# A decoder block on eight cores: block 1's norm and query product ahead of the first softmax tile, and the fourth bank of scores shifted by GpSimd

**Trace summary.** The page is one execution under the profiler, slowest core; times in us unless marked ns, Lnnn a source line. Parts: engine busy times, 40 slices in busy tenths (PEclk is TensorE's granted clock), DMA queues, the critical chain, the costliest instruction groups (busy, mean ns, idle before and its releaser), DMA issues.

```text
span 109.6 us, 3103 instructions; the slowest of 8 cores (105.6 to 109.6 us)
## 1 busy us (share of the span) xinstructions
PE 83.5 (76%) x1316; PEld 72.6 (66%) x1316; DVE 79.0 (72%) x131; ACT 58.6 (53%) x106; POOL 30.9 (28%) x38
## 2 busy tenths in 40 slices
PE   0069979999999936645799968993799865999900
PEld 0069969998967825525399767873699754999800
DVE  3948999964914773779999499699666287469781
ACT  4242275999999983183248635507696802056000
POOL 8600380699960005040000000000009038200340
PEclk9999999999999999999558999999999998599985
DMA  0998899700089100000000000000000000000022
GB/s 21 239 233 277 249 307 326 276 24 0 6 230 318 46 6 0 0 0 0 6 0 0 6 0 6 0 6 0 0 6 0 6 0 0 0 0 0 0 96 96
DMA packets 7324, 7.63 MB, mean 70 GB/s; under 512 B 1680, under 2 KB 6416, under 8 KB 7312
## 3 DMA queue, kind: packets, MB, share of 16 engines
q1 hardware_dynamic: 7040, 7.19, 21.4%
q10 hardware_dynamic: 272, 0.26, 0.9%
HBM read 6.92 MB, written 0.52 MB: 68 GB/s over the span
## 4 chain that ended last, share of the span: by engine, by line
PE 54%; DVE 25%; issue 5%; ACT 5%; DMA 5%; POOL 2%; POOLq 1%; DVEq 0%; ACTq 0%
PE pair L290 8%; PE pair L424 6%; PE big L290 6%; PE big L455 5%; PE big L277 5%; PE pair L277 5%; DMA heads_a<-in_wqk 5%; DVE heads_a L993 4%; DVE e_max L982 4%; PE pair L471 4%; PE pair L547 3%; PE pair L490 3%; PE pair L496 2%; PE big L344 2%; PE pair L375 2%
## 5 line engine op out<-in xcount | busy, mean ns | idle before, releaser
L747 ACT ACTIVATE heads_b<-pair 128x512 f32<-128x512 f32 x16 | 8.7, 591 | 7.8 <-PE pair L471 7.8
L1179 POOL TENSOR_TENSOR w_lo<-q_par,w_hi 128x512 fp32r<-128x512 f32 x2 | 2.6, 1291 | 32.8 <-ACT w_hi L625 32.7
L471 PE MATMUL pair<-ident,heads_a 128*128 128x128 f32 x64 | 9.5, 297 | 2.7 <-issue 2.7
L982 DVE TENSOR_REDUCE e_max<-big 128x16 f32<-128x1024 f32 x8 | 9.7, 1216 | 2.2 <-PE big L455 2.1
L471 PEld LDWEIGHTS pair<-ident,heads_a 128*128 128x128 f32 x64 | 7.6, 151 | 5.2 <-issue 5.2
L993 DVE TENSOR_TENSOR heads_a<-big,e_max 128x1024 f32<-128x1024 f32 x8 | 9.8, 1224 | 0.3
L547 PE MATMUL pair<-w2q,w_lo 128*128 128x256 f32 x32 | 9.6, 326 | 0.1
L547 PE MATMUL pair<-w2q,w_hi 128*128 128x256 f32 x32 | 9.1, 313 | 0.0
L290 PE MATMUL big<-T_hi,w_hi 128*128 128x256 f32 x8 | 2.5, 410 | 6.5 <-ACT w_hi L625 6.5
L547 PEld LDWEIGHTS pair<-w2q,w_lo 128*128 128x128 f32 x32 | 7.0, 219 | 0.4 <-DVE w_lo L1034 0.3
L277 PE MATMUL big<-T_lo,w1q 128*128 128x256 f32 x32 | 6.8, 295 | 0.5 <-DVE T_lo L876 0.5
(11 more groups left out here) (152 smaller groups left out, 245.6 us busy)
## 6 DMA issues: line engine op xcount, KB each, us to landing
w_raw<-in_w SPq DMA_DIRECT2D x2, 1024.0 KB, 8.5
xT_in<-in_xt SPq DMA_DIRECT2D x2, 256.0 KB, 5.0
decay<-in_c_decay SPq DMA_DIRECT2D x1, 512.0 KB, 8.3
cT_in<-in_ct SPq DMA_DIRECT2D x2, 256.0 KB, 6.2
x_in<-in_x SPq DMA_DIRECT2D x2, 256.0 KB, 8.4
out<-x_b SPq DMA_DIRECT2D x4, 128.0 KB, 1.8
heads_a<-in_wqk ACTq DMA_DIRECT2D x1, 256.0 KB, 4.9
heads_a<-in_wqk SPq DMA_DIRECT2D x1, 256.0 KB, 5.9
```

The source lines that it names most:

```text
L471: mm = eng.transpose(turn_bank[r % 2][:, q // 2, q % 2 * P:(q % 2 + 1) * P], flat[:, (4 * r + q) * P:(4 * r + q + 1) * P], ident[:, :])
L747: eng.activation(pT[i % 2][:, r, :, :, :].rearrange("p a b c -> p (a b c)"), turn_bank[r % 2].rearrange("p a b -> p (a b)"), ACT.Exp, scal ...
L982: eng.tensor_reduce(e_max[n][:, heads], score_rows(half), AX.X, ALU.max).then_inc(S["xm"], 1)
```

**Starting point.**

- median of 3 runs: 112.18 us (110.19 to 112.28)
- profiled execution, its own time: 111.59 us
- its span, slowest core: 109.6 us (cores 105.6 to 109.6)
- TensorE busy: 83.5 us (76%)
- VectorE busy: 79.0 us (72%)
- ScalarE busy: 58.6 us (53%)
- GpSimd busy: 30.9 us (28%)
- chain that ended last: TensorE 54%, VectorE 25%, ScalarE 5%

**Reference program.**

```python
x = _layernorm(x + retention(x))            # 16 heads, causal decay, head norm, gate
# cross attention: 32 query heads of 8 features, 8 groups of keys and values
score = jnp.einsum('bhqd,bhkd->bhqk', qh, kh) / math.sqrt(HEAD_DIM)
attn = jax.nn.softmax(score, axis=-1)
out = jnp.einsum('bhqk,bhkd->bhqd', attn, vh)
x = _layernorm(x + out @ Wfc.T + bfc)
# feed forward, weights made ternary in the kernel
scale = jnp.mean(jnp.abs(w)); w_q = jnp.sign(w) * (jnp.abs(w) >= scale * 0.7)
h = gelu(x @ w1_q.T + b1)                   # 256 -> 1024
x = _layernorm(x + h @ w2_q.T + b2)
```

**Modification.** It has four parts.

1. Softmax: VectorE still takes all maxima, but shifts banks 0 and 1 together and then bank 2 alone. ScalarE copies bank 3 to SBUF (`last_scores`), the second maximum waits for that copy, and GpSimd subtracts there (`last_shift`, semaphore `xe`). The next scores wait for VectorE's two shifts as before. `e_max` has a row for each tile.
2. Block 1: its transposes and its query product go ahead of the first softmax work, and so do its high and low parts on ScalarE and VectorE. ScalarE's list has `last_scores(0, 0)` ahead of the high part of block 1, and VectorE's list has the low part ahead of the first maximum.
3. Weights: both thresholds come from one matmul after the query product of block 1; the signs of the first weight move behind the keys, the absolute sums behind the first tile's exponentials, and the four ternary steps of VectorE lie elsewhere. The keys' second copy and the spread values are cut into halves, with other work between.
4. Feed forward: TensorE takes `prob_values(1, 1)` ahead of the first feed forward products and `cross_out(1)` between its second and third; the second norm's transposes of block 0 come after all shift transposes. The moments of the last norm of block 0 move ahead of the second block's splits.

```diff
@@ -152,7 +152,8 @@
         rstd = sb("rstd", [P, NB, 3, TP])
-        e_max = per_block("e_max", [P, XHEADS])
+        e_max = per_block("e_max", [P, TP, XHEADS])
+        s_last = [sb(f"s_last{n}", [P, XHEADS // 4, SEQ]) for n in range(2)]
         vx = sb("vx", [P, NB * TP * XG * XD])
@@ -188,7 +189,6 @@
         turn_bank, mix_bank, row_bank = banks[0], banks[1][1], banks[1][0]
-        mean_bank = [big[:, 3, 0, 0:1], row_bank[:, 0, 0:1]]
         key_bank = [banks[0][0], big[:, 1, :, :]]
@@ -197,7 +197,7 @@
             kx_ps kx_sb vx_ps vx_sb vd vbd
-            xs xm xd xt xp pv ln rd od o2 a2 st2 ag2 ep2 po2 x2d x2b x2T x2Th x2Tl
+            xs xc xm xd xe xt xp pv ln rd od o2 a2 st2 ag2 ep2 po2 x2d x2b x2T x2Th x2Tl
             f h hh hs hs_late hh1 hs1 fo a3 st3 ag3 ep3 po3 y3d""".split()
@@ -397,22 +397,19 @@
-            def weight_means(k):
+            def weight_means():
                 eng.wait_ge(S["w_zero"], 1)
-                eng.wait_ge(S["w_abs"], k + 1)
-                if k == 0:
-                    tile_done(eng, "rm", 1, 1)
-                else:
-                    done(eng, "qx", 1)
-                eng.matmul(mean_bank[k], all_mean[:, :], abs_sum[:, k:k + 1], start=True, stop=True)\
+                eng.wait_ge(S["w_abs"], 2)
+                done(eng, "qx", 1)
+                eng.matmul(row_bank[:, 0, 0:2], all_mean[:, :], abs_sum[:, :], start=True, stop=True)\
                    .then_inc(S["w_abs_all"], 1)
...
                 done(eng, "vx_sb", 0)
-                done(eng, "w_thr", 0)
+                tile_done(eng, "rm", 1, 1)
                 for s in range(2):
@@ -445,7 +442,7 @@
                     done(eng, "kx_sb", 1)
-                    eng.wait_ge(S["vbd"], 1)
+                    eng.wait_ge(S["vbd"], 2)
                 else:
@@ -461,7 +458,10 @@
                 landed(eng, "ident_in")
-                eng.wait_ge(S["xd"], 2 * i + r // 2 + 1)
+                if r == 3:
+                    eng.wait_ge(S["xe"], i + 1)
+                else:
+                    eng.wait_ge(S["xd"], 2 * i + r // 2 + 1)
                 if 4 * i + r >= 2:
@@ -502,7 +502,7 @@
                 if n == 0:
-                    done(eng, "w_thr", 1)
+                    done(eng, "w_thr", 0)
                 else:
@@ -568,25 +568,24 @@
             ctx_keys(1)
-            weight_means(0)
             variances(1)
...
             cross_queries(0)
+            x1_transposes(1)
             cross_scores(0, 0)
+            cross_queries(1)
             shift_transposes(0, 0, 0)
             shift_transposes(0, 0, 1)
-            x1_transposes(1)
             cross_scores(0, 1)
...
             shift_transposes(0, 0, 3)
-            cross_queries(1)
             prob_values(0, 0)
...
             shift_transposes(0, 1, 1)
-            weight_means(1)
+            weight_means()
             cross_scores(1, 0)
@@ -600,15 +599,15 @@
             shift_transposes(1, 1, 1)
-            x2_transposes(0)
             shift_transposes(1, 1, 2)
             shift_transposes(1, 1, 3)
+            x2_transposes(0)
+            prob_values(1, 1)
             feed_forward(0, 0)
             feed_forward(0, 1)
-            prob_values(1, 1)
+            cross_out(1)
             feed_forward(0, 2)
             feed_forward(0, 3)
-            cross_out(1)
             hidden_out(0, 0)
@@ -707,36 +706,45 @@
-            def cross_keys(n):
+            def cross_keys(n, half):
...
                 done(eng, "av", n)
-                for j in range(XJ):
+                for j in (2 * half, 2 * half + 1):
                     mm = eng.activation(kx[n][:, :, :, j, :],
...
                                         ACT.Copy, scale=small[:, j:j + 1])
-                mm.then_inc(S["kx_sb"], 1)
+                if half == 1:
+                    mm.then_inc(S["kx_sb"], 1)
...
-            def cross_values_spread():
+            def cross_values_spread(h):
...
                 eng.wait_ge(S["x_zero"], 1)
-                for h in range(2):
-                    rows = slice(h * SEQ, (h + 1) * SEQ)
-                    src = big[rows, 3, :, :].rearrange("p s c -> p (s c)").rearrange("p (a d) -> p a d", d=XD)
-                    for jj in range(2):
-                        dst = vx_bd[rows, :, :, :, :, jj, (2 * jj + h) * XD:(2 * jj + h + 1) * XD]
-                        mm = copy(dst.rearrange("p s n t g d -> p (s n t g) d"), src)
+                rows = slice(h * SEQ, (h + 1) * SEQ)
+                src = big[rows, 3, :, :].rearrange("p s c -> p (s c)").rearrange("p (a d) -> p a d", d=XD)
+                for jj in range(2):
+                    dst = vx_bd[rows, :, :, :, :, jj, (2 * jj + h) * XD:(2 * jj + h + 1) * XD]
+                    mm = copy(dst.rearrange("p s n t g d -> p (s n t g) d"), src)
                 mm.then_inc(S["vbd"], 1)
...
                 copy(qx[n][:, :, :], o[:, :, :]).then_inc(S["qx"], 1)
+
+            def last_scores(n, t):
+
+                i = TP * n + t
+                tile_done(eng, "xs", n, t)
+                if i >= 2:
+                    eng.wait_ge(S["xe"], i - 1)
+                copy(s_last[i % 2][:, :, :], big[:, 3, :, :].rearrange("p c (j s) -> p (c j) s", s=SEQ))\
+                    .then_inc(S["xc"], 1)
@@ -796,41 +804,48 @@
             input_high("cT", 1)
-            weight_signs(0)
             squares(0)
             eng.preload_act_table_set("natural_log_exp_and_others")
-            cross_keys(0)
+            cross_keys(0, 0)
+            cross_keys(0, 1)
             cross_values()
-            weight_sizes(0)
+            weight_signs(0)
             head_logs(0)
...
             squares(1)
-            cross_keys(1)
+            cross_keys(1, 0)
             head_logs(1)
             head_rstd(1)
-            cross_values_spread()
+            cross_keys(1, 1)
+            cross_values_spread(0)
             norm_rstd(0, 1)
+            cross_values_spread(1)
             high_part("x1T", 0)
+            norm_rstd(1, 1)
             cross_queries(0)
-            norm_rstd(1, 1)
+            last_scores(0, 0)
+            high_part("x1T", 1)
             weight_signs(1)
+            cross_queries(1)
             exponent(0, 0, 0)
             exponent(0, 0, 1)
-            high_part("x1T", 1)
+            last_scores(0, 1)
             exponent(0, 0, 2)
             exponent(0, 0, 3)
+            weight_sizes(0)
             weight_sizes(1)
-            cross_queries(1)
             weight_logs(0, 0)
...
             exponent(0, 1, 1)
+            last_scores(1, 0)
             exponent(0, 1, 2)
...
             exponent(1, 0, 1)
+            last_scores(1, 1)
             exponent(1, 0, 2)
@@ -838,9 +853,9 @@
             norm_rstd(0, 2)
-            high_part("x2T", 0)
             exponent(1, 1, 2)
             exponent(1, 1, 3)
+            high_part("x2T", 0)
             eng.preload_act_table_set("gelu_and_others")
@@ -973,24 +988,28 @@
-            def score_rows(half):
-                return big[:, 2 * half:2 * half + 2, :, :].rearrange("p r c (j s) -> p (r c j) s", s=SEQ)
+            def score_rows(low, high):
+                return big[:, low:high, :, :].rearrange("p r c (j s) -> p (r c j) s", s=SEQ)
...
                 tile_done(eng, "xs", n, t)
+                if half == 1:
+                    tile_done(eng, "xc", n, t)
                 heads = slice(half * XHEADS // 2, (half + 1) * XHEADS // 2)
-                eng.tensor_reduce(e_max[n][:, heads], score_rows(half), AX.X, ALU.max).then_inc(S["xm"], 1)
+                eng.tensor_reduce(e_max[n][:, t, heads], score_rows(2 * half, 2 * half + 2), AX.X, ALU.max)\
+                   .then_inc(S["xm"], 1)
...
                 i = TP * n + t
-                heads = slice(half * XHEADS // 2, (half + 1) * XHEADS // 2)
+                low, high = ((0, 2), (2, 3))[half]
+                heads = slice(low * XHEADS // 4, high * XHEADS // 4)
                 part_done(eng, "xm", n, 2 * t + half)
...
                     done(eng, "av", i)
-                eng.tensor_tensor(e_sb[i % 2][:, heads, :], score_rows(half), bcast(e_max[n][:, heads], 2, SEQ),
+                eng.tensor_tensor(e_sb[i % 2][:, heads, :], score_rows(low, high), bcast(e_max[n][:, t, heads], 2, SEQ),
                                   ALU.subtract).then_inc(S["xd"], 1)
@@ -998,16 +1017,16 @@
-            def thresholds(k):
-                done(eng, "w_abs_all", k)
-                eng.tensor_scalar(thr[:, k:k + 1], mean_bank[k], 0.7, None, ALU.mult).then_inc(S["w_thr"], 1)
+            def thresholds():
+                done(eng, "w_abs_all", 0)
+                eng.tensor_scalar(thr[:, :], row_bank[:, 0, 0:2], 0.7, None, ALU.mult).then_inc(S["w_thr"], 1)
...
                 part = slice(half * F * D // (2 * P), (half + 1) * F * D // (2 * P))
-                done(eng, "w_thr", k)
+                eng.wait_ge(S["w_thr"], 1)
                 eng.scalar_tensor_tensor(out=o[:, part], in0=raw[:, part], scalar=thr[:, k:k + 1], in1=o[:, part],
```

(40 more changed lines are left out.)

**After the run.** The kernel now needs 4.2% less time.

The median fell from 111.36 us (4 runs) to 105.72 us (4 runs, 105.28 to 106.61). The ratio is 0.958, 95% interval 0.949 to 0.966, so the change takes 4.7 us away, 3.8 to 5.7. The ratio compares fast runs alone (some executions are slower, with the cores of a die at a lower granted clock), while the medians take in all runs and lie 5.6 us apart.

What follows compares the result with a forecast made beforehand. The prediction took the softmax tiles to be bound by VectorE alternating with the next scores, and TensorE's order behind them to reach the end. It summed 0.2 + 1.7 = 1.9 us gained, giving 110.3 us, range 108.2 to 112.4.

Steps and rivals of the forecast that it cites:

- about 2 us earlier, less 0.3 us: Behind the softmax: block 1's output product and second norm come about 2 us earlier, less 0.3 us for block 0's high part.
- a loss of 0.3 us: Behind the softmax: block 0's later high part takes 0.3 us off the gain of about 2 us.
- TensorE's idle time ahead of the last transposes: Before block 1's second norm's transposes: TensorE idles there, so the earlier output product and norm reach the end, 1.7 us.
- The softmax stage as a whole gives about 0.2 us: Softmax stage: shorter shifts' 2.4 us, set against a later first maximum and the absolute sums, leave about 0.2 us.
- 0.6 us from each of four tiles: Four softmax tiles: halving VectorE's second shift of 1.22 us takes about 0.6 us from each, 2.4 us in all.
- The first maximum 1.9 us later, less 0.5 us: Softmax start: waiting for bank 3's copy and block 1's high and low parts costs 1.9 us; earlier head norms return 0.5.
- The two absolute sums as a cost of about 1.5 us: Ahead of the third tile: a ternary step and thresholds wait behind two ScalarE sums of 1.9 us each, plus 1.5 us.
- The rival: Softmax: absolute sums delay first logarithms and second exponentials 2 us more, feed forward starts late, 114.5 us; slower by over 2%: 0.07.

**Why the prediction was wrong.**

The kernel took 105.72 us, where 110.3 us were forecast with a range of 108.2 to 112.4. The direction and the place were right, the size was not: 1.9 us were forecast and 4.7 us came. **The main cause is the order of TensorE's work behind the softmax.** With this order, and what belongs to it on ScalarE and VectorE, put alone into the kernel before, it took 107.05 us against 111.66 us, by the ratio 4.4 us less; with only this order taken out of the kernel after, 110.90 us, which is the old time within its interval.

- **The step that failed: "about 2 us earlier, less 0.3 us", 1.7 us, as all that the new order brings.** The mechanism was right, but the term was mis-sized: it measured 4.4 us (3.7 to 5.2). Three things were missing in it. The sizes here are means of the eight cores, kernel before against the kernel with only the new order.
  - *The path itself, 2.9 us and not 1.7.* Counted from the end of VectorE's last shift (the subtraction of the maxima of the last tile), the last transposes, of block 1's second norm, start 16.0 us later before and 13.1 us later with the new order. The prediction counted the feed forward pass that stood ahead of the last probability product. It left out that the transposes of the last score banks stood behind block 0's transposes, which waited for block 0's norm: they started 1.3 us after the shift and now start 0.1 us after it. Moving block 0's transposes and high part back was a gain, and was counted as a loss of 0.3 us. This is read from the traces; no run takes it apart from the pass.
  - *The clock behind the idle time, 1.0 us.* The prediction named TensorE's idle time ahead of the last transposes and counted only its length. On six of eight cores the granted clock fell behind it, to 0.51 on the slowest, and the first half of block 0's second feed forward product took 2.78 to 3.31 us instead of 1.92 us. With 18 matmuls that nobody reads put into this idle time in the kernel before, the clock stayed at 1.00 on all cores and the kernel became 0.9 us faster (0.4 to 1.4). The row that tells of it, the 5 near the end of the row of the granted clock, was on the page.
  - *The moved moments of block 0's last norm, 0.6 us in the profiles.* They were left out of the sum. From block 1's first feed forward product to its last sums it is 7.9 us without the move and 7.3 us with it. Without the move the new order still took 107.03 us, so in the times this is not resolved.

  These make 4.5 us, close to the 4.4 us measured. The split is by the profiles; only the 0.9 us of the clock is measured by itself.
- **"The softmax stage as a whole gives about 0.2 us": not so in the stage, nearly so in the time.** The last shift ended 1.4 us earlier (73.5 instead of 74.9 us, mean of the eight cores). But with the order behind it put back, all the rest of the change gave 0.2 us by the ratio (between 0.9 us faster and 0.5 us slower), and 0.8 us by the medians. The old order waited for block 0's norm and not for that shift, and so passed on only half of the gain. With the new order nothing waits in this way: the kernel after is shorter than the one with only the new order by 1.2 us in the mean of the cores' spans, which the times, with intervals of over 1 us, neither show nor exclude. That the forecast sum of 0.2 us comes near the ratio is luck, as the next terms show.
- **0.6 us from each of four tiles: the size was right for the instruction, wrong for the path.** VectorE's second shift went from 1.22 to 0.69 us. Yet GpSimd's shift alone in the kernel before brought 0.7 us (0.3 to 1.2), not 2.4. At the first tile VectorE only waited longer for ScalarE's high part, 1.71 us in place of 0.15 us.
- **The first maximum 1.9 us later, less 0.5 us: too much.** Between the slowest cores it moved by 1.1 us, from 47.92 to 49.04 us, but in the mean of the eight cores only by 0.4 us.
- **The two absolute sums as a cost of about 1.5 us: the wait is there, its cost was not measured.** They stand one behind the other in the chain, 3.8 us of ScalarE, and VectorE idles for 1.8 us behind them. The rival, which made them worth 2 us more and the kernel 114.5 us, didn't come about: the third tile's first maximum was at 62.6 us, before at 63.2 us.
- Both halves of the new order count. With the output product put back behind all four feed forward products, and the probability product left ahead of them, the kernel took 108.74 us: the last transposes came 1.3 us later after the last shift than with the whole new order, and the clock fell again on five cores.

The Trainium skill, "TensorE: Matmul & The Clock Gate", Part 1, "What's actually happening", says that the array's clock is gated by how busy it has been of late, and has just two levels, 1.2 and 2.4 GHz. The trace agrees: after a stretch with 0.23 us of work in 2.2 us the slowest core's granted clock went to 0.51 for 3.5 us, and the matmuls of 256 columns started 0.21 us apart instead of 0.12.

**What to carry to other kernels.**

Where an engine list stalls just ahead of a critical step, look at what stands between the step and the last thing it needs: three calls moved on TensorE, with what belongs to them on the other engines, brought 4.4 us, a new division of the subtraction among three engines alone 0.7 us. Measure such a path from an event that both kernels share, over all cores; slowest core against slowest core mixes in how late each came to it. Read the row of the granted clock behind each idle stretch of TensorE, and count the slower matmuls behind it as part of what the stretch costs; a few matmuls put into it show what that is. A shorter instruction on VectorE is worth its time only at the places where VectorE is not waiting for another engine right after it.

**What the runs showed of the hardware that was not expected.**

- The clock's fall differs from core to core in one execution: TensorE idled for 2.04 us ahead of the last transposes on each of the eight cores of the kernel before, and behind that two cores kept 1.00 and six did not. In the kernel with the late output product three cores kept it, behind the same idle time.
- GpSimd and VectorE ran longer beside each other. With GpSimd's shift alone added, VectorE's ternary step took 1.56 us where it began during GpSimd's shift, and 1.28 us elsewhere. In the kernel after, GpSimd's first low part began during a ternary step and took 1.78 us, where it took 1.29 us in the kernel before; the ternary step kept its 1.27 us. The Trainium skill, "SBUF — State Buffer", section "Who interferes with whom", says that a VectorE instruction with two inputs in SBUF contends with a GpSimd instruction that reads SBUF, and that the one issued first holds the other up. The trace agrees in both cases, the later one being 0.28 and 0.5 us longer, though no run here isolates it.
- GpSimd's subtraction of 512 columns took 1.04 us with the maxima broadcast over 64 keys each, where 512 columns of two full inputs took 1.29 us in the kernel before. No run here takes the two apart.
- GpSimd's power of 128x2 took 1.02 to 1.04 us in some places and 0.71 to 0.73 us in most others. Its idle time ahead does not explain it: in the kernels before and after, the longer ones followed idle times of 4.7 us or more and the shorter ones at most 2.2 us, but in the kernel with the late output product one took 1.03 us after 1.9 us of idle time and the next, on several cores, 0.71 us after 3.7 us. The cause stays open.
